# A six-stage transformer stack on one core: identity products at the start of three attentions, later settings, and the last stage's statistics and norms placed elsewhere

## The chip, the cores and the metric

One core of one Trainium2 chip runs the whole program as a single launch. The metric is the device time of that core in microseconds (us). TensorE is named PE in the rows, VectorE is DVE, ScalarE is ACT, GpSimd is POOL and SyncE is SP.

## The reference

`x` is 32 sequences of 128 positions and 256 features. Six blocks follow each other, each on the plain layer norm (mean and variance over the features, no weights) of the running `x`:

```
x = x + _L0_attn_ref(_layernorm(x), ...)               # rotary, causal attention, 16 heads of 16
x = x + _L0_xattn_ref(_layernorm(x), ctx_1024, ...)    # one head, softmax over 128 keys
x = x + _L0_ffn_ref(_layernorm(x), ...)                # router, best of 8 experts
x = x + _L1_attn_ref(_layernorm(x), ...)               # 16 heads, window of 64
x = x + _L1_xattn_ref(_layernorm(x), ctx_1024, ...)    # RMS norm of q and k, rotary, 16 heads
x = x + _L1_ffn_ref(_layernorm(x), ...)

def _L1_ffn_ref(x, clip_x, clip_down, w_gate, w_up, w_down):
    xq = _act_fake_quant(x, clip_x[0])     # scale = sigmoid(clip) * max|x| / 127, over all of x
    gate = xq @ fake_quant(w_gate).T
    up = xq @ fake_quant(w_up).T
    h = _act_fake_quant(silu(gate) * up, clip_down[0])
    return h @ fake_quant(w_down).T
```

The last block needs the largest normed value of the whole `x` before it can quantise any of it.

## The kernel before, in words

`x` stays in on-chip memory as `x_all`, 32 sequences (`B`) of a 128 by 256 tile. The stages are `l0a`, `l0x`, `l0f`, `l1a`, `l1x` and `l1f`; each is a block of five instruction streams, one for each engine, in an order written out by hand and joined by semaphores. A new stage begins when all engines have left the former one.

`l0a`, `l1a` and `l1x` are one function, `heads_attention`. `pipeline` calls `body(t, ...)` for t = 0 to 36; in turn t the engines do step XN (norm applied, turned by TensorE) of sequence t-1, step PR (projections of q, k and v) of t-2, QK (copies of q and k, by ScalarE) of t-3, SC (scores, softmax) of t-4 and PV (weighted values, output projection, addition to `x_all`) of t-5. Turns 0 to 3 only fill the pipeline: no scores yet. Turns 32 to 36 drain it: nothing is left of XN, then of PR, and so on. Matrix products are in 32 bits; for the most exact ones each operand is split into a high and a low part and three products are taken (`l0a_qk_bank`, `l0a_vm_bank`).

The norm of a sequence is made in four steps: on VectorE `bn_stats` and `bn_aggr` (mean and variance, `norm_statistics`, lines 127 and 129), on GpSimd variance plus epsilon and the power -1/2 (`norm_rstd`, 135 and 137), on VectorE the application (540, or 563 in `l0a`). VectorE clears the value buffer `v` and the buffer `neg_max_parts` in its turn 0 (lines 555 to 558); `v_ready` tells that it is done, which only the first writing of values waits for, in turn 2. In `l1a` the rows that the experts computed are gathered by GpSimd (`gather`, 761), one sequence at a time, four buffers deep, and VectorE adds them to `x_all` (`add_row`, 529) before that sequence's statistics.

`l1f` begins with a block that prepares weights and norms. SyncE loads three weight matrices; VectorE takes their scales (1625), ScalarE multiplies by the inverse (1571), VectorE clips (1618), ScalarE makes bfloat16 integers of them (1577), TensorE turns them (1590), ScalarE copies them out (1582), and TensorE spreads the last scale over a row (1595). Between these steps VectorE takes the statistics of all 32 sequences (`statistics`, 1612 and 1614), GpSimd makes `rstd` and `offset` in units of four sequences (1544 to 1553), ScalarE applies the 32 norms into `xn_all` (1561), and VectorE takes the largest magnitude of each unit (1642). At the end VectorE copies the spread row (1646) and the overall largest value goes through TensorE twice; then the next block starts.

## Time and profile before

| what | value |
|---|---|
| time, median of 3 runs | 1391.27 us (1390.51 to 1392.92) |
| the profiled execution's own time | 1388.47 us |
| its span in the trace | 1386.7 us |
| TensorE busy | 1186.3 us, 86% of the span |
| VectorE busy | 1102.7 us, 80% |
| ScalarE busy | 721.8 us, 52% |
| GpSimd busy | 627.3 us, 45% |
| `l0a` starts | 14.9 us |
| `l1a` starts, first gather | 596.5 us |
| `l1x` starts | 915.8 us |
| `l1f` starts | 1223.2 us, its first block ends at 1264.4 |

Busy time is a sum over stages. Start times of instructions say more here, since each stage hands over to the next at one moment: what makes a stage end sooner moves everything behind it.

### The profile page before, as it was taken

How to read it: one execution, taken by the hardware profiler on the slowest of the kernel's cores; microseconds unless marked ns; L12 is line 12 of the kernel's file. 1: busy time of each engine (PE TensorE's matmuls, PEld its weight loads, DVE VectorE, ACT ScalarE, POOL GpSimd, SP SyncE). 2: the span in 40 equal slices, each digit the busy share in tenths (PEclk: the TensorE clock that was granted, in tenths of full speed). 3: DMA queues.
4: the chain of work that ended last, by engine and by line, in shares of the span. 5: the costliest groups of instructions: out<-in, count | busy, mean ns of one | idle time of the engine just before them, and what ended most of it. 6: DMA issues, size and time to landing. Idle time of an engine off the chain costs nothing. (4 is left out here: it accounts for less than half of the span.)

```text
span 1386.7 us, 43560 instructions
## 1 busy us (share of the span) xinstructions
PE 1186.3 (86%) x15329; PEld 942.0 (68%) x15334; DVE 1102.7 (80%) x2813; ACT 721.8 (52%) x1740; POOL 627.3 (45%) x1042
## 2 busy tenths in 40 slices
PE   2899999997998677959999999968999999815856
PEld 2677777775887575747777777747888888713423
DVE  4788888873998786548888888758999999776987
ACT  1455555552443212224555455537777777657766
POOL 3677777764225672041222222135555555334419
PEclk9999999998999557989999999979999999966989
DMA  8999000000110114510000000000000000020003
GB/s 275 375 343 336 0 0 0 1 3 17 43 42 23 50 70 141 161 48 16 15 15 11 15 15 5 3 20 17 16 15 15 15 15 13 2 64 1 1 0 122
DMA packets 80783, 81.08 MB, mean 58 GB/s; under 512 B 5616, under 2 KB 77040, under 8 KB 80368
## 3 DMA queue, kind: packets, MB, share of 16 engines
q1 hardware_dynamic: 70704, 65.75, 14.6%
q0 software_dynamic: 3072, 8.39, 1.8%
q10 hardware_dynamic: 6912, 5.71, 1.2%
q8 instruction: 54, 0.88, 0.3%
q14 instruction: 41, 0.34, 0.1%
HBM read 31.87 MB, written 47.97 MB: 58 GB/s over the span
## 5 line engine op out<-in xcount | busy, mean ns | idle before, releaser
L498 DVE TENSOR_REDUCE l1x_neg_max<-l1x_scores 128x4 f32<-128x512 f32 x128 | 82.1, 683 | 19.4 <-PE l1x_scores L359 19.4
L498 DVE TENSOR_REDUCE l0a_neg_max<-l0a_scores 128x4 f32<-128x512 f32 x128 | 79.5, 683 | 20.2 <-PE l0a_scores L371 20.1
L807 POOL TENSOR_SCALAR_AFFINE_SELECT l0a_probs_t<-l0a_probs_t 128x512 f32<-128x512 f32 x128 | 95.3, 745 | 0.0
L135 POOL TENSOR_TENSOR l1a_var_eps<-l1a_mean_var,eps 128x1 f32<-128x1 f32 x32 | 6.1, 191 | 190.2 <-DVE l1a_mean_var L129 190.2
L794 POOL TENSOR_TENSOR l0a_by_sin<-l0a_qk,tables 128x256 f32<-128x256 f32 x64 | 57.2, 916 | 75.9 <-DVE l0a_qk L590 75.9
L498 DVE TENSOR_REDUCE l1a_neg_max<-l1a_scores 128x4 f32<-128x512 f32 x128 | 79.3, 680 | 5.6 <-PE l1a_scores L371 5.6
L513 DVE TENSOR_TENSOR l1a_probs_t<-l1a_probs_t,tables 128x512 f32<-128x512 f32 x128 | 82.3, 685 | 0.9 <-ACT l1a_probs_t L664 0.9
L664 ACT ACTIVATE l0a_probs_t<-l0a_scores 128x512 f32<-128x512 f32 x128 | 69.9, 614 | 21.7 <-PE l0a_scores L399 21.7
L664 ACT ACTIVATE l1a_probs_t<-l1a_scores 128x512 f32<-128x512 f32 x128 | 66.1, 603 | 21.8 <-PE l1a_scores L399 21.8
L794 POOL TENSOR_TENSOR l1x_by_sin<-l1x_qk,l_rope 128x256 f32<-128x256 f32 x64 | 45.0, 724 | 59.9 <-ACT l1x_qk L705 59.9
L664 ACT ACTIVATE l1x_probs_t<-l1x_scores 128x512 f32<-128x512 f32 x128 | 66.6, 637 | 1.3 <-PE l1x_scores L399 1.3
L317 PE MATMUL l1a_qk_bank<-l1a_xn_t,L_attn_w_in_sb 128*128 128x128 f32 x512 | 63.8, 279 | 1.4 <-ACT l1a_k_t L674 1.4
L317 PEld LDWEIGHTS l1a_qk_bank<-l1a_xn_t,L_attn_w_in_sb 128*128 128x128 f32 x512 | 61.0, 195 | 1.8 <-issue 1.8
L761 POOL DMA_INDIRECT l1a_row_in<-rows_out,slots x32 | 32.5, 1014 | 55.3 <-DMA rows_out<-l0f_y 49.3
L801 POOL TENSOR_TENSOR l1x_by_cos<-l1x_by_cos,l1x_by_sin 128x512 f32<-128x512 f32 x32 | 40.9, 1277 | 26.6 <-DVE l1x_by_cos L521 26.6
L693 ACT ACTIVATE l1a_o_wide<-l1a_o_bank 128x512 f32<-128x512 f32 x32 | 19.1, 597 | 64.6 <-PE l1a_o_bank L411 64.6
L1879 POOL TENSOR_TENSOR x_all<-x_all,l1f_addend 128x256 f32<-128x256 f32 (+1 forms) x32 | 35.2, 1132 | 35.9 <-DVE l1f_addend L1819 35.9
L693 ACT ACTIVATE l0a_o_wide<-l0a_o_bank 128x512 f32<-128x512 f32 x32 | 19.1, 598 | 58.1 <-PE l0a_o_bank L411 58.1
L713 ACT ACTIVATE l1a_neg_max_t<-l1a_vm_bank,tables 128x128 fp32r<-128x128 f32 x64 | 20.0, 363 | 55.7 <-PE l1a_vm_bank L391 55.7
L359 PEld LDWEIGHTS l1x_scores<-l1x_k_t,l1x_q_t 32*128 32x128 f32 x1024 | 31.5, 186 | 21.4 <-ACT l1x_probs_t L664 16.9
L359 PE MATMUL l1x_scores<-l1x_k_t,l1x_q_t 32*128 32x128 f32 x1024 | 37.6, 283 | 9.0 <-ACT l1x_probs_t L664 8.8
L1188 PE MATMUL l0f_router_bank<-L_router_sb,l0f_xn_t 128*128 128x8 f32 x128 | 32.7, 366 | 14.1 <-ACT l0f_xn_t L1360 14.1
(400 smaller groups left out, 3974.4 us busy)
## 6 DMA issues: line engine op xcount, KB each, us to landing
rows_in<-zeros SPq DMA_DIRECT2D x16, 2048.0 KB, 17.3
l0f_xn<-rows_in SPq DMA_DIRECT2D x39, 128.0 KB, 2.3
rows_out<-l0f_y ACTq DMA_DIRECT2D x39, 128.0 KB, 1.8
l0x_c_t<-in_ctx_t SPq DMA_DIRECT2D x32, 128.0 KB, 2.1
l1x_c_t<-in_ctx_t SPq DMA_DIRECT2D x32, 128.0 KB, 2.1
out<-x_all SPq DMA_DIRECT2D x8, 512.0 KB, 2.9
x_all<-in_x SPq DMA_DIRECT2D x1, 3584.0 KB, 13.2
L_experts_sb<-in_L_experts SPq DMA_DIRECT2D x1, 2048.0 KB, 10.9
```

The lines of the kernel that those rows point to most:

```text
L317: last = pe.matmul(qk_bank[:, f * S:(f + 1) * S], w_in[:, c, f * P:(f + 1) * P], xn_t[:, par, c, :], start=c == 0, stop=c == KC - 1)
L359: last = pe.matmul(score_banks[g][:, j * S:(j + 1) * S], q_t[strip, par, c, :], k_t[strip, par, half, c, :], start=j == 0, stop=True, skip ...
L498: dve.tensor_reduce(neg_max[:, g, :], score_banks[g][:].rearrange("p (j s) -> p j s", j=4), axis=AX.X, op=ALU.max, negate=True).then_inc(m ...
L513: dve.tensor_tensor(probs_t[:, g, :, :], probs_t[:, g, :, :], keep[:, None, :].broadcast_to([P, 4, S]), ALU.min).then_inc(zeroed, 1)
L664: act.activation(probs_t[:, g, :, :].rearrange("p j s -> p (j s)"), score_banks[g][:], ACT.Exp).then_inc(exp_done, 1)
L693: act.activation(o_wide[:], o_bank[:], ACT.Copy).then_inc(o_wide_done, 1)
L761: pool.indirect_dma_start(row_in[:, b % 4, :], None, rows_out, bass.IndirectOffsetOnAxis(ap=slots[:, b:b + 1], axis=0)).then_inc(row_loade ...
L794: last = pool.tensor_tensor(dst[:, :, :, f, :], src[:, :, :, 1 - f, :], sin[:, :, f, :][:, :, None, :].broadcast_to([P, 2, H, HD // 2]), A ...
L801: pool.tensor_tensor(by_cos[:], by_cos[:], by_sin[:], ALU.add).then_inc(turned, 1)
L807: pool.affine_select(probs_t[:, g, :, :], probs_t[:, g, :, :], [[0, 4], [1, S]], ALU.is_ge, 0.0, base=0, channel_multiplier=-1).then_inc(z ...
L1188: last = pe.matmul(router_bank[:, 0:E], xn_t[:, b % 2, c, :], w_router[:, c, :], start=c == 0, stop=c == KC - 1)
L1879: pool.tensor_tensor(seq(x, n), seq(x, n), addend[:, s, :], ALU.add).then_inc(x_done, 1)
```

## The change

The change has five parts.

1. `keep_busy(n)` issues n products of the 128 by 128 identity with itself into the fourth scores bank, which is not in use yet. They stand in turns 1, 2 and 3 of the three attentions: in `l0a` 6, then 4, 8 and 4, then 6; in `l1a` 26, then 4 and 4; in `l1x` 6, then 4 and 6. That is 28, 34 and 16, together 78.
2. VectorE's clearing of `v` and `neg_max_parts` (`values_ready`) goes from turn 0 to turn 2: in `l1x` to its start, in `l0a` behind the third sequence's statistics, in `l1a` behind `next_norm`.
3. GpSimd issues the third gather of `l1a` ahead of the first `norm_rstd`.
4. The statistics of 21 sequences for `l1f` are taken by VectorE in `l1x`'s turns 32 to 36, at three places of a turn: behind `o_n`, behind `o_t` and behind the addition to `x_all`. They are kept in a tile (`by_row`) that shares its place with `slots` and `gates` of the earlier stages.
5. In `l1f` VectorE starts with the 11 statistics that are left, in one piece. Its magnitudes are spread between the clips, and it applies the last eight norms itself, which ScalarE did before.

```diff
+DRAIN_PLACES = ((0, 2, 1), (0, 2, 1), (2, 2, 1), (2, 2, 4), (0, 2, 0))
+DRAIN_STATS = sum(map(sum, DRAIN_PLACES))
...
+            def keep_busy(n):
+                for _ in range(n):
+                    pe.matmul(score_banks[HG - 1][:, 0:P], k.ident[:], k.ident[:], start=True, stop=True,
+                              skip_group_check=True)
+
...
             def body(t, phase, live):
+                filling = isinstance(t, int) and t < SC
+                if filling and t == XN:
+                    keep_busy(6 if rotated else 26)
+                if filling and t == PR:
+                    keep_busy(4)
...
                     project_v(t - PR, (phase - PR) % 2)
+                if filling and t == PR:
+                    keep_busy(8 if x_split else 6 if late else 4)
+                if filling and t > PR and x_split:
+                    keep_busy(6)
...
                     turn_qk(t - PR)
+                    if filling and t == PR:
+                        keep_busy(4)
...
+            def late_statistics(t, place):
+                if late_stats is None or not isinstance(t, int) or t < B:
+                    return
+                for _ in range(DRAIN_PLACES[t - B][place]):
+                    b = next(spare)
+                    dve.wait_ge(x_done, b + 1)
+                    dve.bn_stats(norm.stats[:, b % 2, :], x[:, b, :])
+                    dve.drain()
+                    dve.bn_aggr(late_stats[:, b, :], norm.stats[:, b % 2, :])
...
                 gather(0)
                 gather(1)
+                gather(2)
                 norm_rstd(pool, norm, k, 0, 0)
-                gather(2)
                 gather(3)
...
-                    pool.wait_ge(mean_done, U * u + U)
+                    waits(pool, mean_done, U * u + U - DRAIN_STATS)
...
-                norms(3 * B // 4, B)
...
-                statistics(0, B // 2)
+                statistics(DRAIN_STATS, B)
...
-                statistics(B // 2, 3 * B // 4)
...
+                magnitudes(0, 2)
                 clip(0, "gate")
                 clip(1, "up")
-                statistics(3 * B // 4, B)
+                magnitudes(2, 4)
                 clip(2, "down")
...
+                for b in range(3 * B // 4, B):
+                    dve.wait_ge(rstd_done, b // U + 1)
+                    dve.tensor_scalar(xn_all[:, b // U, b % U * D:(b % U + 1) * D], x[:, b, :],
+                                      mean_var[:, b, 0:1], rstd[:, b:b + 1], ALU.subtract, ALU.mult
+                                      ).then_inc(last_xn_done, 1)
+                magnitudes(4, UNITS)
```

VectorE at the start of `l0a`, before the change, from the first memset to the first use of the projections (`l0a_qk`):

```order
L555 MEMSET l0a_neg_max_parts 128x128
L556 MEMSET l0a_v 128x2048
L558 MEMSET l0a_v 128x64
L127 BN_STATS l0a_stats<-x_all 128x6
L129 BN_AGGR l0a_mean_var<-l0a_stats 128x2
L563 TENSOR_SCALAR l0a_xn<-x_all,l0a_mean_var,l0a_rstd 128x256
...
L590 TENSOR_TENSOR l0a_qk<-l0a_qk_bank,L_attn_bias_sb 128x512
```

The same stretch of VectorE in the changed kernel:

```order
L131 BN_STATS l0a_stats<-x_all 128x6
L133 BN_AGGR l0a_mean_var<-l0a_stats 128x2
L599 TENSOR_SCALAR l0a_xn<-x_all,l0a_mean_var,l0a_rstd 128x256
...
L585 MEMSET l0a_neg_max_parts 128x128
L586 MEMSET l0a_v 128x2048
L588 MEMSET l0a_v 128x64
L628 TENSOR_TENSOR l0a_qk<-l0a_qk_bank,L_attn_bias_sb 128x512
```

The three memsets stood ahead of the first statistics and now stand directly ahead of the first reading of the projections.

TensorE at the start of `l1a`, before (`l1a_turn_bank` receives the turned norms, `l1a_qk_bank` and `l1a_vm_bank` the projections):

```order
L285 MATMUL l1a_turn_bank<-tables,l1a_xn 128x128 x4
L317 MATMUL l1a_qk_bank<-l1a_xn_t,L_attn_w_in_sb 128x128 x8
L335 MATMUL l1a_vm_bank<-L_attn_w_in_sb,l1a_xn_t 128x256 x2
L285 MATMUL l1a_turn_bank<-tables,l1a_xn 128x128 x2
L317 MATMUL l1a_qk_bank<-l1a_xn_t,L_attn_w_in_sb 128x128 x8
```

The same in the changed kernel; the rows from `tables` alone are the identity products:

```order
L280 MATMUL l1a_scores<-tables 128x128 x26
L294 MATMUL l1a_turn_bank<-tables,l1a_xn 128x128 x2
L280 MATMUL l1a_scores<-tables 128x128 x4
L294 MATMUL l1a_turn_bank<-tables,l1a_xn 128x128 x2
L326 MATMUL l1a_qk_bank<-l1a_xn_t,L_attn_w_in_sb 128x128 x8
L344 MATMUL l1a_vm_bank<-L_attn_w_in_sb,l1a_xn_t 128x256 x2
L280 MATMUL l1a_scores<-tables 128x128 x4
L294 MATMUL l1a_turn_bank<-tables,l1a_xn 128x128 x2
```

34 products were added, 26 of them ahead of the first turned norm.

ScalarE in the first block of `l1f`, before:

```order
L1561 ACTIVATE l1f_xn_all<-x_all,l1f_offset,l1f_rstd 128x256 x16
L1571 ACTIVATE l1f_gate_raw<-l1f_gate_raw,l1f_gate_inverse 128x256 x6
L1571 ACTIVATE l1f_up_raw<-l1f_up_raw,l1f_up_inverse 128x256 x6
L1571 ACTIVATE l1f_down_raw<-l1f_down_raw,l1f_down_inverse 128x704 x2
L1561 ACTIVATE l1f_xn_all<-x_all,l1f_offset,l1f_rstd 128x256 x8
L1577 ACTIVATE l1f_gate_ints<-l1f_gate_raw 128x1536
L1577 ACTIVATE l1f_up_ints<-l1f_up_raw 128x1536
L1577 ACTIVATE l1f_down_ints<-l1f_down_raw 128x1408
L1561 ACTIVATE l1f_xn_all<-x_all,l1f_offset,l1f_rstd 128x256 x8
L1582 ACTIVATE l1f_gate_t<-l1f_turn 128x704 x2
```

And in the changed kernel, from the second group of norms on:

```order
L1603 ACTIVATE l1f_xn_all<-x_all,l1f_offset,l1f_rstd 128x256 x8
L1619 ACTIVATE l1f_gate_ints<-l1f_gate_raw 128x1536
L1619 ACTIVATE l1f_up_ints<-l1f_up_raw 128x1536
L1619 ACTIVATE l1f_down_ints<-l1f_down_raw 128x1408
L1623 ACTIVATE l1f_gate_t<-l1f_turn 128x704
```

The last eight norms are gone from between the integers and the copies; VectorE has them now, behind its third clip.

## Rows read from the trace of the kernel before

**Rows 1.** Busy us by engine in chosen stretches, then granted TensorE clock and DMA share

```profile
29.00:35.00 6.00, 4.75 (x16) 3.65 (x14) 1.64 (x5) 1.50 (x4) 1.76 (x4) 0.50 1.02 405
597.00:608.00 11.00, 2.73 (x12) 2.36 (x13) 6.04 (x15) 0.77 (x2) 7.43 (x12) 0.50 0.22 61
914.00:926.00 12.00, 6.07 (x22) 4.62 (x21) 5.12 (x12) 3.44 (x7) 3.61 (x8) 0.50 0.16 45
1223.00:1264.00 41.00, 7.04 (x43) 4.89 (x43) 35.82 (x95) 30.92 (x57) 15.62 (x34) 0.50 0.17 53
```

**Rows 2.** Timeline, start of l0a: start us, length us, engine, line, [idle before]

```profile
15.51 1.76 DVE L556 MEMSET l0a_v<- 128x2048 f32 x1 [0.37 <-issue]
...
23.13 1.05 PE L298 MATMUL l0a_qk_bank<-L_attn_w_in_low,l0a_xn_t 128*128 128x512 f32 x2
...
25.08 0.69 DVE L590 TENSOR_TENSOR l0a_qk<-l0a_qk_bank,L_attn_bias_sb 128x512 f32<-128x512 f32 x1 [2.75 <-PE l0a_qk_bank L298]
...
31.95 1.06 PE L298 MATMUL l0a_qk_bank<-L_attn_w_in_low,l0a_xn_t 128*128 128x512 f32 x2
...
50.84 0.62 PE L298 MATMUL l0a_qk_bank<-L_attn_w_in_low,l0a_xn_t 128*128 128x512 f32 x2
```

**Rows 3.** Timeline, start of l1a; the last row is of the gathers' tile

```profile
600.62 0.19 POOL L135 TENSOR_TENSOR l1a_var_eps<-l1a_mean_var,eps 128x1 f32<-128x1 f32 x1 [1.85 <-DVE l1a_mean_var L129]
...
603.94 0.66 PE L285 MATMUL l1a_turn_bank<-tables,l1a_xn 128*128 128x128 f32 x2 [10.54 <-DVE l1a_xn L540]
...
606.41 3.16 PE L317 MATMUL l1a_qk_bank<-l1a_xn_t,L_attn_w_in_sb 128*128 128x128 f32 x16
...
610.53 0.38 ACT L745 ACTIVATE l1a_v<-l1a_vm_bank 128x256 f32<-128x256 f32 x1 [3.50 <-PE l1a_vm_bank L335]
...
616.82 1.95 PE L317 MATMUL l1a_qk_bank<-l1a_xn_t,L_attn_w_in_sb 128*128 128x128 f32 x16
...
DMA to landing us min/median/max: 2.7/2.8/4.7
```

**Rows 4.** Timeline, start of l1x

```profile
919.38 0.66 PE L285 MATMUL l1x_vm_bank<-tables,l1x_xn 128*128 128x128 f32 x2 [4.36 <-DVE l1x_xn L540]
...
922.10 1.92 PE L303 MATMUL l1x_qk_bank<-L_xattn_w_in_sb,l1x_xn_t 128*128 128x256 f32 x4
...
928.86 1.03 PE L303 MATMUL l1x_qk_bank<-L_xattn_w_in_sb,l1x_xn_t 128*128 128x256 f32 x4
```

**Rows 5.** Timeline, VectorE in the drain of l1x

```profile
1208.32 0.42 DVE L653 TENSOR_TENSOR x_all<-l1x_o_bank,x_all 128x256 f32<-128x256 f32 x1 [1.22 <-PE l1x_o_bank L454]
...
1214.81 0.42 DVE L626 COPY l1x_o_t<-l1x_o_bank 128x256 f32<-128x256 f32 x1 [1.50 <-PE l1x_o_bank L427]
...
1219.57 0.26 DVE L595 RECIPROCAL l1x_share<-l1x_o_bank 128x16 f32<-128x16 f32 x1 [2.69 <-PE l1x_o_bank L420]
```

**Rows 6.** Timeline, first block of l1f

```profile
1223.21 0.43 DVE L1612 BATCH_NORM_STATS2 l1f_stats<-x_all 128x6 f32<-128x256 f32 x1 [0.32 <-PEq L842]
...
1225.74 0.20 POOL L1544 TENSOR_TENSOR l1f_var_eps<-l1f_mean_var,eps 128x4 f32<-128x4 f32 x1 [2.00 <-DVE l1f_mean_var L1614]
...
1232.32 1.75 DVE L1625 TENSOR_REDUCE l1f_gate_scale<-l1f_gate_raw 128x6 f32<-128x1536 f32 x1
...
1243.91 2.07 ACT L1561 ACTIVATE l1f_xn_all<-x_all,l1f_offset,l1f_rstd 128x256 f32<-128x256 f32 x4 [1.09 <-POOL l1f_offset L1553]
...
1247.38 2.07 ACT L1561 ACTIVATE l1f_xn_all<-x_all,l1f_offset,l1f_rstd 128x256 f32<-128x256 f32 x4 [1.40 <-POOL l1f_offset L1553]
...
1251.11 9.10 DVE L1642 TENSOR_REDUCE l1f_seq_max<-l1f_xn_all 128x4 f32<-128x1024 f32 x8
...
1253.38 4.03 ACT L1561 ACTIVATE l1f_xn_all<-x_all,l1f_offset,l1f_rstd 128x256 f32<-128x256 f32 x8
...
1261.05 0.42 DVE L1646 COPY l1f_down_row<-l1f_row_bank 128x256 f32<-128x256 f32 x1 [0.84 <-PE l1f_row_bank L1595]
```

**Rows 7.** Line 540, durations in ns, min/median/max

```profile
L540 DVE TENSOR_SCALAR l1x_xn<-x_all,l1x_mean_var,l1x_rstd x32: 344/1315/1324, 918.9 to 1180.7; 128x256 f32 x24, 128x256 f32<-128x256 f32 x8
```

More of the change, by code:

```diff
@@ L550, in _, with values_ready @@
                 norm_statistics(dve, norm, k, x, 0, 0)
+            spare = iter(range(DRAIN_STATS))
+            def late_statistics(t, place):
[7 more added lines that the diff above has]
+                    dve.bn_aggr(late_stats[:, b, :], norm.stats[:, b % 2, :])
+            def values_ready():
+                dve.memset(neg_max_parts[:].bitcast(F32), 0.0)
+                dve.memset(v[:], 0.0).then_inc(v_ready, 1)
+                dve.wait_ge(v_ready, 1)
+                dve.memset(v[:, :, :, HD:HD + 1], 1.0).then_inc(v_ready, 1)
             def body(t, phase, live):
                 par, xp = phase % 2, (phase - XN) % 2
-                if isinstance(t, int) and t == 0:
-                    dve.memset(neg_max_parts[:].bitcast(F32), 0.0)
-                    dve.memset(v[:], 0.0).then_inc(v_ready, 1)
-                    dve.wait_ge(v_ready, 1)
-                    dve.memset(v[:, :, :, HD:HD + 1], 1.0).then_inc(v_ready, 1)
+                first_values = isinstance(t, int) and t == PR
+                if first_values and late:
+                    values_ready()
                 if not ahead and live(XN):
@@ L570, in body @@
                     norm_statistics(dve, norm, k, x, t, par)
+                if first_values and not ahead:
+                    values_ready()
                 if live(SC):
@@ L600, in body @@
                                       ).then_inc(o_n_done, 1)
+                    late_statistics(t, 0)
                 if live(PR) and late:
@@ L610, in body @@
                     next_norm(t, phase, live)
+                    if first_values:
+                        values_ready()
                 if live(PR) and rotated and not late:
@@ L626, in body @@
                     dve.tensor_copy(o_t[:].rearrange("p c t -> p (c t)"), o_tp).then_inc(o_t_done, 1)
+                    late_statistics(t, 1)
                 if live(PR) and rotated and not late:
@@ L653, in body @@
                     dve.tensor_tensor(seq(x, b), out_p, seq(x, b), ALU.add).then_inc(x_done, 1)
+                    late_statistics(t, 2)
                 if live(SC) and keep is not None:
@@ L1424, in unit, with quantised_ffn @@
     return x[:, bass.ds(u, 1)].rearrange("p a n -> p (a n)")
-def quantised_ffn(nc, name, x, k, w_gate, w_up, w_down, clips, out, loads):
+def quantised_ffn(nc, name, x, k, mean_var, w_gate, w_up, w_down, clips, out, loads):
     with ExitStack() as ctx:
@@ L1479, in quantised_ffn @@
             stats = sb("stats", [P, 2, 6], F32, part)
-            mean_var = sb("mean_var", [P, B, 2], F32, part)
             var_eps = sb("var_eps", [P, B], F32, part)
@@ L1634, in _, with magnitudes @@
                 step(dve.reciprocal(sig[:], exps[:]))
-                statistics(B // 2, 3 * B // 4)
+                def magnitudes(first, last):
+                    for u in range(first, last):
+                        if u < 3 * UNITS // 4:
+                            dve.wait_ge(xn_done, U * u + U)
+                        else:
+                            dve.wait_ge(last_xn_done, U * (u + 1 - 3 * UNITS // 4))
+                        dve.tensor_reduce(seq_max[:, U * u:U * u + U],
+                                          xn_all[:, u, :].rearrange("p (s d) -> p s d", d=D), axis=AX.X,
+                                          op=ALU.max, apply_absolute_value=True).then_inc(xn_maxed, 1)
+                magnitudes(0, 2)
                 clip(0, "gate")
                 clip(1, "up")
-                statistics(3 * B // 4, B)
+                magnitudes(2, 4)
                 clip(2, "down")
-                for u in range(UNITS):
-                    dve.wait_ge(xn_done, U * u + U)
-                    dve.tensor_reduce(seq_max[:, U * u:U * u + U],
-                                      xn_all[:, u, :].rearrange("p (s d) -> p s d", d=D), axis=AX.X,
-                                      op=ALU.max, apply_absolute_value=True).then_inc(xn_maxed, 1)
+                for b in range(3 * B // 4, B):
[4 more added lines that the diff above has]
+                magnitudes(4, UNITS)
                 dve.wait_ge(row_done, 1)
@@ L1933, in decoder @@
         clips = sb("clips", [P, 2])
+        by_row = sb("by_row", [P, 2 * B])
+        slots, gates = by_row[:, 0:B].bitcast(U32), by_row[:, B:2 * B]
+        final_mean_var = by_row[:].rearrange("p (b n) -> p b n", n=2)
         x_loaded = [sem("x_loaded0"), sem("x_loaded1")]
@@ L1964, in decoder @@
             row_loaded = [sem(f"row_loaded{i}") for i in range(4)]
-            slots = big("slots", [P, B], U32)
-            gates = big("gates", [P, B])
             rows_in = nc.dram_tensor("rows_in", (ROWS, D), F32, kind="Internal").ap()
@@ L2145, in decoder @@
                             w["L1_xattn_w_out"], batch_rope=l1_rope, ctx_t=a["ctx_t"],
+                            late_stats=final_mean_var,
                             loads=[(halved["L1_xattn_w_in"], 2 * KC), loaded["L1_xattn_w_out"]])
-        quantised_ffn(nc, "l1f", x, k, a["w_gate"], a["w_up"], a["w_down"], clips, out, [])
+        quantised_ffn(nc, "l1f", x, k, final_mean_var, a["w_gate"], a["w_up"], a["w_down"], clips, out, [])
 PI_PARTS = [6.28125, float(np.float32(0.0019350051879882812)),
```

6 lines of the change are left out of this document (3 added, 3 removed).

## Prediction, written before the changed kernel ran

> **What bounds the kernel now.** I read the windows first, for the granted clock where an attention fills its pipeline; then the timeline at the four places that the change touches; then the waits in brackets there. In the steady turns nothing changes, so a head start gained in a fill should last to the end of its stage, and each stage hands it on.
>
> In the fills TensorE mostly runs at 1.2 GHz: granted 0.50 from 29 to 35 us, 597 to 608 and 914 to 926, after stretches in which it stood idle [rows 1]. Two 512-column products take 1.06 us there against 0.62 later [rows 2]; the eight products of the first q and k take 3.16 against 1.95 [rows 3]; four of 256 columns 1.92 against 1.03 [rows 4]. At the very start of `l0a` the same pair takes 1.05 [rows 2], so it is at half clock too. What is late there is the norm: TensorE waited 10.54 us for the first normed tile of `l1a` and 4.36 for that of `l1x` [rows 3, 4], and VectorE's big memset of 1.76 us stands ahead of it [rows 2].
>
> In `l1f`'s first block (1223 to 1264) VectorE is busy 35.8 of 41 us and ScalarE 30.9 [rows 1]. ScalarE's stream ends it: norms, scaling, integers, eight more norms (4.03 us), copies, and only behind the first copies can TensorE turn the last weights and spread the row for which VectorE waits at 1261.05 [rows 6]. VectorE had finished its eight magnitudes 0.84 us before.
>
> **Part by part, `l1f` first.** Three things leave ScalarE's stream. GpSimd stood 2.00 us for the first four statistics [rows 6]; those are ready now, and it is held only by its own memsets, so the first norm comes 1.9 us sooner. ScalarE's two waits of 1.09 and 1.40 us [rows 6] go, as GpSimd can run ahead from stored statistics: 2.5. The eight norms go: 1253.38 to 1257.31 by the rows, 3.9 of the 4.03 [rows 6]. Sum 8.3 us.
>
> Does VectorE then end it? Sixteen statistics filled 1223.21 to 1232.32 [rows 6], 0.57 each. Eleven end at 1229.5; scales and small steps take 6.9 as before (1236.4); two magnitudes at 9.10/8 = 1.14 (1238.7); two clips, one magnitude pair and the third clip bring it to 1243.5; eight norms at the 0.34 that line 540 takes at its fastest [rows 7] end at 1246.3; four magnitudes at 1250.9. TensorE's row would be there at 1261.0 - 8.3 = 1252.7. VectorE stays 1.8 us ahead: hidden. If the norms take more than 0.57 each it is no longer so.
>
> **The drain of `l1x`.** The 21 statistics cost 21 x 0.57 = 12 us of VectorE. They stand in its waits: pairs in 1.22 and 1.50, one in about 1.0, four in 2.69 [rows 5]. A pair needs 1.14 in 1.22, so the margin is thin; behind it wait the addition to `x_all` and thus TensorE's next weighted values. Bounds: 0 if all fit, 12 if none does. The row says nearly 0; I take 0.2 us of loss. Last stage and drain: 8.1.
>
> **`l0a`.** The stage starts at 14.9 us and the big memset ends at 17.3 [rows 2], ahead of the first statistics; moving the memsets brings the first norms forward 2.4 us. They now stand ahead of the first reading of the projections, which waited 2.75 us [rows 2]: VectorE would reach it at 22.5 instead of 25.08, so 2.6 are won if the projection is done by then, and 1.6 if it is still at half clock. The second projection, three pairs, is 3 x (1.06 - 0.62) = 1.3 shorter at full clock. The turns of q and k and the first masks give 0.7. 4.6 in all; bounds 2.0 (no clock) and 5.2.
>
> **`l1a`.** The first mean is there at 600.6, GpSimd needs 0.9 us for `rstd` and VectorE 0.4 for the norm; without the memset ahead of it the tile can be turned at 602.0 instead of 603.94 [rows 3], 1.9 sooner. GpSimd had waited 1.85 us for that mean [rows 3]; the third gather, about a microsecond, now lies in that wait, costs nothing there and brings its row 2.6 us forward. The 26 products, at 1.95/8 = 0.244 us [rows 3], take 6.3 of the 10.54 us that TensorE stood, so they end before the norm. The first q and k are then 1.2 us shorter. But the memsets come out behind the fourth row's statistics, about 606.9 to 609.3, and ScalarE's first copy of the values, at 610.53 [rows 3], waits for them. So of 3.1 won only 1.1 passes. Bounds: 0.4 and 2.0. The low one is the gather: one landing took 4.7 us against a median of 2.8 [rows 3]; if it is the fourth row's again, the memsets start that much later.
>
> The Trainium skill (SBUF — State Buffer, "Who interferes with whom") says that GpSimd is shut out of descriptor writing while VectorE runs a form that uses both of its ports, so a gather can look slow for that reason. The landing row agrees in kind. With 4.7 again for the fourth row, `l1a` would give 0.4 in place of 1.1.
>
> **`l1x`.** The first norm is no longer behind the memset: 1.4 sooner. But the clock is low there after the drain of `l1a`, and the six products at twice 0.244 take 2.9 us from 915.8, to 918.7; the first turn was at 919.38 [rows 4]. That leaves 0.7. The first q and k projection is some 1.4 us shorter at full clock (its first four products alone 1.92 to 1.03 [rows 4]), and one later half-clock stretch at 930 should go, 0.4. I take 2.4; bounds 1.0 and 3.5, because where the clock falls next may shift and `l1x` has no products from turn 3 on.
>
> **The sum.** 8.1 + 4.6 + 1.1 + 2.4 = 16.2 us. Made against the profiled execution's own 1388.5 it is 1372.3. That execution lies 2.8 under the median of the runs, 1391.3; the result is a median, so 1391.3 - 16.2 = 1375 us. 0.2% is 2.8 us, about what a measurement of this kernel can tell from no change.
>
> **Rivals.**
>
> *The products don't hold the clock.* It rises no sooner; settings, gather and last stage stand. `l0a` 2.0, `l1a` 0.7, `l1x` 0.7, last stage 8.1: 11.5 us, 1380. For it: in `l0a` TensorE still idles 1.6 us ahead of the first turned q and k. Against: the filled stretches leave less idle time than the steady ones at full clock do. Chance 0.15.
>
> *The products run at half clock ahead of work.* 26 x 0.49 = 12.7 us from about 594.5 ends at 607.2, where the first turn of `l1a` stood at 603.94: 3.3 later. `l0a` and `l1x` give about 0.5 each. Then 8.1 + 1.0 - 3.3 = 5.8, 1385.5. For it: granted 0.50 from 597 on [rows 1]. Against: TensorE then stood idle; in the changed kernel it goes on within about a microsecond. Chance 0.07.
>
> *VectorE ends the last stage.* In `l1x` line 540 takes 1.3 us in the median and 0.34 at its fastest [rows 7]; the long ones run beside GpSimd's work. Eight at 1.3 end VectorE's stream at 1258.7 instead of 1250.9, so of 8.3 only 61.05 - 58.7 = 2.3 is left: 10.2 in all, 1381. It needs GpSimd busy from 1243 on; its chains of 2.3 us a unit would end at 1241.7. Chance 0.06.
>
> The same section of the Trainium skill says that the second to issue fully blocks when VectorE's two-port form meets a GpSimd instruction. The median of line 540 agrees. By it the norms would be slow only if GpSimd's chains ran that late.
>
> *Slower: the products are not covered.* What decides is the wait in which each group of products lies. If none lay in idle time, 78 x 0.244 = 19.0 us would exceed the 16.2 at full clock: 2.8 slower, 1394; at half clock 22 slower. The point is 0.21 us uncovered for each of the 78. Against it stands the wait of 10.54 us [rows 3], in which a third of them lie. Chance 0.03.
>
> *The statistics don't hide.* The change then doesn't do what it says: the drain grows by their 12 us, which leaves 16.2 - 12 = 4 us, 1387; with a fill that gives nothing either it is no change. The drain's waits speak against it [rows 5]. Chance 0.03.
>
> **How the numbers follow.** Forecast (gain 13 to 19) 0.66; the five rivals 0.15, 0.07, 0.06, 0.03 and 0.03. Adding the high bounds of the terms (8.3 + 5.2 + 2.0 + 3.5 = 19) gives 1372, the low ones of the fills (8.1 + 2.0 + 0.4 + 1.0 = 11.5) 1380. The range takes 1370 to 1382, with 1.5 us for the spread of the runs; it holds the forecast, the first rival and most of the third. Faster 0.95, same 0.02, slower 0.03: slower is the uncovered products, same most of the last rival.
>
> **What would show it.** Granted clock 1.00 in `l1a`'s first turns and the first q and k near 1.95 us; the first turned norm of `l1a` about 601.9 less what `l0a` gave. Each stage's start against before: `l0x` 4.6 sooner, `l1a` the same 4.6, `l1x` 5.7, `l1f` 7.9, and the end of `l1f`'s first block 16.2. The drain at its old length, VectorE's eight norms at about 0.34, a wait for TensorE ahead of the copied row. I would be wrong if the clock falls inside the filled turns, if ScalarE's copy of the values in `l1a` waits longer for VectorE, or if VectorE has no wait at the end of `l1f`'s first block.

## The result

The changed kernel takes 1377.18 us, median of 4 runs (1375.71 to 1378.96), against 1392.1 (1390.51 to 1395.62) for the kernel before on the same chip: ratio 0.9892, 95% interval 0.9873 to 0.9912, so 14.9 us or 1.1% faster. A second series gave 1376.28 against 1390.43, ratio 0.9899 (0.9885 to 0.9913). The profiled execution took 1376.25 us, span 1374.5, mean granted clock 0.932 (before: 1386.7 and 0.923). The spans differ by 12.2 us only, as the profiled execution of before was a fast one among its runs.

How many microseconds sooner than before each point of the program comes, by the start of the instruction named:

| Point | before, us | after, us | sooner |
|---|---|---|---|
| `l0x` starts | 338.4 | 333.9 | 4.5 |
| `l1a` starts (first statistics) | 599.9 | 595.7 | 4.2 |
| `l1a`, first copy to `o_t` | 630.9 | 627.6 | 3.3 |
| `l1a`, last copy to `o_t` | 912.5 | 910.8 | 1.6 |
| `l1x` starts | 915.8 | 914.2 | 1.6 |
| `l1x`, first copy to `o_t` | 951.3 | 946.6 | 4.7 |
| `l1x`, last copy to `o_t` | 1220.8 | 1216.3 | 4.6 |
| `l1f` starts | 1223.2 | 1218.6 | 4.6 |
| `l1f`'s first activation scale | 1263.1 | 1249.2 | 13.9 |
| first addend of `l1f`'s output | 1346.2 | 1333.2 | 13.0 |
| last addend | 1381.0 | 1369.8 | 11.2 |
| end of the span | 1386.7 | 1374.5 | 12.2 |

Each line of the table is a difference of two single profiles.

The stage to look at is `l1a`: it was to add a microsecond and took 2.6 away. The windows that answer to [rows 1], with the last turn of `l1a` as 904:914 (columns as there):

```profile
590.00:596.00 6.00, 5.38 (x33) 5.41 (x34) 0.82 (x2) 0.00 (x0) 2.94 (x3) 0.72 0.22 67
596.00:606.00 10.00, 7.63 (x63) 7.10 (x61) 6.79 (x19) 1.25 (x4) 7.53 (x12) 1.00 0.22 60
606.00:616.00 10.00, 8.35 (x78) 6.97 (x78) 3.60 (x10) 2.96 (x9) 1.75 (x3) 0.83 0.07 20
904.00:914.00 10.00, 5.81 (x42) 3.56 (x42) 2.94 (x7) 0.60 (x1) 0.00 (x0) 0.54 0.00 0
916.00:922.00 6.00, 6.00 (x40) 5.90 (x40) 4.13 (x10) 2.69 (x6) 3.36 (x7) 0.79 0.13 35
1218.00:1249.00 31.00, 6.93 (x43) 4.86 (x43) 27.50 (x58) 26.45 (x49) 13.69 (x34) 0.51 0.21 70
```

The clock is full from 596 to 606, where it had been half, but it is down again for part of 606 to 616 (0.83).

**The start of `l0a`**, timeline of the changed kernel, answering to [rows 2]:

```profile
20.84 1.76 DVE L586 MEMSET l0a_v<- 128x2048 f32 x1 [0.38 <-issue]
...
21.10 0.63 PE L307 MATMUL l0a_qk_bank<-L_attn_w_in_low,l0a_xn_t 128*128 128x512 f32 x2
...
22.71 0.65 DVE L628 TENSOR_TENSOR l0a_qk<-l0a_qk_bank,L_attn_bias_sb 128x512 f32<-128x512 f32 x1
...
29.14 0.63 PE L307 MATMUL l0a_qk_bank<-L_attn_w_in_high,l0a_xn_low 128*128 128x512 f32 x2
```

The big memset now runs in the time of the projection instead of ahead of the first statistics, a pair of products takes 0.63 where it took 1.05, and VectorE reads the projection at 22.71 with no wait, 2.4 us sooner.

**The start of `l1a`**, answering to [rows 3]:

```profile
590.62 7.67 PE L280 MATMUL l1a_scores<-tables 128*128 128x128 f32 x52 [1.44 <-PEq L1454]
...
597.63 0.42 DVE L560 TENSOR_SCALAR l1a_xn<-x_all,l1a_mean_var,l1a_rstd 128x256 f32<-128x256 f32 x1 [0.81 <-POOL l1a_rstd L141]
...
600.55 1.95 PE L326 MATMUL l1a_qk_bank<-l1a_xn_t,L_attn_w_in_sb 128*128 128x128 f32 x16
...
603.49 1.76 DVE L586 MEMSET l1a_v<- 128x2048 f32 x1 [0.38 <-issue]
...
605.52 0.38 ACT L788 ACTIVATE l1a_v<-l1a_vm_bank 128x256 f32<-128x256 f32 x1 [4.38 <-DVE l1a_v L588]
...
607.05 2.97 PE L326 MATMUL l1a_qk_bank<-l1a_xn_t,L_attn_w_in_sb 128*128 128x128 f32 x16 [2.58 <-ACT l1a_k_t L717]
609.81 1.78 PE L344 MATMUL l1a_vm_bank<-L_attn_w_in_sb,l1a_xn_t 128*128 128x256 f32 x4
```

The 26 products (two records each) end just as the first norm is there (VectorE makes it from 597.63 to 598.05): they took 7.67 us, where the prediction reckoned 6.3 at full clock, as the first of them ran at half clock (0.72 granted from 590 to 596). The first q and k take 1.95. Then ScalarE stands 4.38 us for VectorE's memsets; its copies of q and k are queued behind that copy of the values, and TensorE stands 2.58 us. The next q, k and values then run at half clock: 2.97 and 1.78 where the kernel before took 2.02 and 1.03 for the same work. No gather of this stage took over 3.2 us to land, where one had taken 4.7.

**The start of `l1x`**, answering to [rows 4]:

```profile
914.33 2.90 PE L280 MATMUL l1x_scores<-tables 128*128 128x128 f32 x12 [0.94 <-PEq L885]
917.02 0.63 PE L294 MATMUL l1x_vm_bank<-tables,l1x_xn 128*128 128x128 f32 x2
...
919.08 1.03 PE L312 MATMUL l1x_qk_bank<-L_xattn_w_in_sb,l1x_xn_t 128*128 128x256 f32 x4
```

The six products take 2.90 us, at half clock, and the first turned norm stands right behind them, 0.7 us sooner after the stage's start than before. The four products of the first q and k take 1.03 instead of 1.92.

**The last turn of `l1a`**, first of the kernel before, then of the changed one:

```profile
908.65 1.08 PE L411 MATMUL l1a_o_bank<-l1a_probs_t,l1a_v 128*32 128x128 f32 x32 [1.72 <-DVE l1a_probs_t L513]
...
910.52 0.66 PE L420 MATMUL l1a_o_bank<-tables,l1a_o_wide 128*128 128x128 f32 x4 [0.80 <-ACT l1a_o_wide L693]
```

```profile
905.46 1.93 PE L420 MATMUL l1a_o_bank<-l1a_probs_t,l1a_v 128*32 128x128 f32 x32 [1.72 <-DVE l1a_probs_t L533]
...
908.19 1.11 PE L429 MATMUL l1a_o_bank<-tables,l1a_o_wide 128*128 128x128 f32 x4 [0.80 <-ACT l1a_o_wide L736]
...
910.11 0.69 PE L436 MATMUL l1a_o_bank<-tables,l1a_o_n 128*128 128x128 f32 x2 [0.81 <-DVE l1a_o_n L636]
```

The same products at half clock. From the copy to `o_t` of the turn before to that of the last turn it is 8.71 us, where it was 7.15.

**The drain of `l1x` and `l1f`'s first block**, answering to [rows 5, 6]:

```profile
1210.25 0.42 DVE L667 COPY l1x_o_t<-l1x_o_bank 128x256 f32<-128x256 f32 x1 [0.35 <-PE l1x_o_bank L436]
...
1215.02 0.26 DVE L633 RECIPROCAL l1x_share<-l1x_o_bank 128x16 f32<-128x16 f32 x1 [0.40 <-PE l1x_o_bank L429]
...
1219.25 0.20 POOL L1586 TENSOR_TENSOR l1f_var_eps<-by_row,eps 128x4 f32<-128x4 f32 x1
...
1221.19 7.97 ACT L1603 ACTIVATE l1f_xn_all<-x_all,l1f_offset,l1f_rstd 128x256 f32<-128x256 f32 x16 [2.35 <-POOL l1f_offset L1595]
...
1235.39 4.03 ACT L1603 ACTIVATE l1f_xn_all<-x_all,l1f_offset,l1f_rstd 128x256 f32<-128x256 f32 x8
...
1239.19 2.67 DVE L1693 TENSOR_SCALAR l1f_xn_all<-x_all,by_row,l1f_rstd 128x256 f32<-128x256 f32 x8
1241.78 4.59 DVE L1682 TENSOR_REDUCE l1f_seq_max<-l1f_xn_all 128x4 f32<-128x1024 f32 x4
...
1247.09 0.43 DVE L1698 COPY l1f_down_row<-l1f_row_bank 128x256 f32<-128x256 f32 x1 [0.72 <-PE l1f_row_bank L1636]
```

In the drain VectorE's wait of 1.50 us has shrunk to 0.35, that of 2.69 to 0.40, and the two statistics behind `o_t` take the place of the 1.22; none of its own work is later. GpSimd waits for no mean, ScalarE's sixteen norms run without a gap, the eight norms on VectorE take 0.33 each, and VectorE waits 0.72 us for TensorE's row.

### The profile page after: what moved, and what is told of

The parts are those of the page before. It is cut to its first block and busy times, and to the rows that moved or that the text cites. A ratio compares the mean times of both kernels' runs of the same rounds, so it can differ in the third digit from the quotient of the medians.

```text
span 1374.5 us, 43878 instructions
## 1 busy us (share of the span) xinstructions
PE 1203.9 (88%) x15485; PEld 959.5 (70%) x15490; DVE 1107.2 (81%) x2821; ACT 718.6 (52%) x1732; POOL 625.6 (46%) x1042
## 5 line engine op out<-in xcount | busy, mean ns | idle before, releaser
L804 POOL DMA_INDIRECT l1a_row_in<-rows_out,by_row x32 | 32.2, 1007 | 55.6 <-DMA rows_out<-l0f_y 49.6
```

Of the source, the lines that this page charges most:

```text
L804: pool.indirect_dma_start(row_in[:, b % 4, :], None, rows_out, bass.IndirectOffsetOnAxis(ap=slots[:, b:b + 1], axis=0)).then_inc(row_loade ...
```

## Experiments

Each is given by its edit against the changed kernel, or against `e3_values_first` where it says so. Ratios are to the kernel before, run on the same chip.

**The last stage's part alone.** `keep_busy` makes no products, the memsets stand at turn 0, the gather order is the old one (not all lines are shown).

```
-                for _ in range(n):
+                for _ in range(0):
...
+                if isinstance(t, int) and t == 0:
+                    values_ready()
```

> Only the last stage's part of the change is kept: statistics in l1x's drain, last eight norms on VectorE. No products, old settings, old gather order. If the last stage is worth what the trace after shows (the first block of l1f 9.3 us shorter, the drain no longer): 9 us under the kernel before, about 1383. If VectorE ended the last stage, or the statistics did not hide, or if part of that gain only came with the sooner clock: 2 to 6 under it. First block of l1f from 41.0 to about 31.5 us.

Measured 1384.46 us against 1390.43: ratio 0.9954 (0.9941 to 0.9967), 6.0 us (4.6 to 8.2 by the interval). In its profile the first block lasts 30.5 us from ScalarE's first instruction to the activation scale (1228.4 to 1258.9), against 39.9 before: 9.4 won. But every earlier stage of that execution, which the edit leaves as before, was later than in the profile of before, 5.2 us by the start of `l1f`. The block's gain is shown. The whole gained less than the 9 us that I expected: behind the block 2.1 us of the gain went again (4.2 us sooner than before at the activation scale, 2.1 at the last addend), as 1.7 us did in the changed kernel, and 9.4 less 2.1 lies between 4.6 and 8.2. So what is lost there does not come from the products.

**No identity products.** Only the first of the edits above.

> The changed kernel with none of the 78 identity products; settings, gather order and last stage stay. Theory: the products hold TensorE's clock and are worth about 3.7 us (l0a 2.5, l1x 1.7, l1a near nothing as the values' memsets end that fill): 1381. Rival: the gain in the fills is from the settings alone, the products give nothing: 1377, like the changed kernel. The first q and k of l1a would take 3.16 us again instead of 1.95.

Measured 1381.96 (1377.91 to 1383.13), ratio 0.993 (0.9917 to 0.9944). `l0x` starts 2.1 us sooner than before, against 4.5 with products. The start of `l1a` there (timeline, TensorE):

```profile
603.77 3.15 PE L326 MATMUL l1a_qk_bank<-l1a_xn_t,L_attn_w_in_sb 128*128 128x128 f32 x16
606.75 1.03 PE L344 MATMUL l1a_vm_bank<-L_attn_w_in_sb,l1a_xn_t 128*128 128x256 f32 x4
...
610.22 2.02 PE L326 MATMUL l1a_qk_bank<-l1a_xn_t,L_attn_w_in_sb 128*128 128x128 f32 x16 [2.22 <-ACT l1a_k_t L717]
```

The first q and k are slow again, but the second are fast, and the fill of `l1a` wins 0.8 us, where the changed kernel lost 0.9. In this stage of the changed kernel the products did harm: the low clock left the first turn's work and came down on the second's, behind the wait for the values. In the fill of `l1x` they are worth 1.7 us (1.4 won without them, 3.1 with them). Over the whole program they are worth 4.3 us (0.993 against 0.9899 of the changed kernel in the same series, 0.0031 of 1390). In the profiles the difference is 5.8 us, and 2.5 of it lie where neither kernel has products: in the profile of `e2_no_products`, and in no other, the clock fell in the drain of `l1x`, which took that much longer:

```profile
1206.81 2.08 PE L463 MATMUL l1x_o_bank<-L_xattn_w_out_sb,l1x_o_t 128*128 128x256 f32 x4 [0.52 <-DVE l1x_o_t L667]
```

The same four products take 1.13 us in the changed kernel. No run tells whether this fall has to do with the products.

**The values' memsets ahead of the first gathered row.**

```
             if gathered is not None:
+                values_ready()
                 add_row(0, 0)
...
-                    if first_values:
+                    if first_values and gathered is None:
                         values_ready()
```

> The changed kernel, but in l1a VectorE clears v and sets its ones ahead of the first gathered row, where it waits 5.5 us for the row's landing anyway. Theory: the memsets behind the fourth statistics held ScalarE's first copy of the values and with it q and k, so TensorE stood 2.58 us and its clock fell at 607.9. Then that wait goes (2.1 us) and perhaps the 1.7 us at half clock with it: 1373.5 to 1375.3 against 1377.2. Rival: the l1a fill is ended by the rows' landings or GpSimd's rstd: no change, 1377. The x-add lead of l1a's first turn over the kernel before is 3.3 us in the changed kernel; it would be 5.4 or more.

Measured 1374.05 (1369.45 to 1375.46), ratio 0.9878 (0.9863 to 0.9894). Timeline:

```profile
590.76 1.76 DVE L568 MEMSET l1a_v<- 128x2048 f32 x1 [0.38 <-issue]
...
603.12 0.38 ACT L789 ACTIVATE l1a_v<-l1a_vm_bank 128x256 f32<-128x256 f32 x1 [2.33 <-PE l1a_vm_bank L344]
...
604.65 2.02 PE L326 MATMUL l1a_qk_bank<-l1a_xn_t,L_attn_w_in_sb 128*128 128x128 f32 x16 [0.52 <-ACT l1a_k_t L718]
606.51 1.03 PE L344 MATMUL l1a_vm_bank<-L_attn_w_in_sb,l1a_xn_t 128*128 128x256 f32 x4
```

TensorE stands 0.52 us instead of 2.58, and the second q, k and values are at full clock. `l1a`'s fill now wins 2.8 us (4.6 sooner at its start, 7.4 at its first `o_t`) where it lost 0.9: 3.7 in the trace, and 2.9 by the ratios of the same series (0.9878 against 0.9899; the two intervals just overlap, so it is the trace that shows it). The rival, that landings end this fill, falls.

**The changed kernel again.**

> The changed kernel once more, to see whether the clock falls at the same places in a second profile. In the first one l1a's last turn ran at half clock from 904.9 us on and lost 1.6 us against the kernel before. If the fall there is bound to the work: the same again, time 1377.2. If it is bound to a grid in time that the work meets by chance: the last turn of l1a may be 1.6 us shorter in this profile, and the runs of one kernel differ by 1 to 2 us for that reason.

Measured 1376.28 (1375.62 to 1377.60). The last turn of `l1a`:

```profile
905.78 1.94 PE L420 MATMUL l1a_o_bank<-l1a_probs_t,l1a_v 128*32 128x128 f32 x32 [1.72 <-DVE l1a_probs_t L533]
```

At half clock again, and every point of the table within 0.6 us of the first profile. But this does not bind the fall to the work: across the profiles, with the same code in that turn in all kernels but the last three, it varies. From each profile's timeline, us of the second q and k of `l1a`, and of its last turn (from copy to copy into `o_t`), then from that copy to the start of `l1x`:

| Kernel | second q, k | last turn | to `l1x` |
|---|---|---|---|
| before; `e1_last_stage_alone` | 2.02; 2.02 | 7.15; 7.53 | 3.34; 3.35 |
| changed; `e4_same_again` | 2.97; 2.68 | 8.71; 8.70 | 3.34; 3.35 |
| `e8_norms_back`; `e11_statistics_back` | 3.41; 3.44 | 7.85; 7.86 | 3.35; 3.35 |
| `e2_no_products` | 2.02 | 8.71 | 3.35 |
| `e3_values_first`; `e6_l1f_held` | 2.02; 2.02 | 8.71; 7.86 | 3.34; 3.34 |
| `e9_52_products`; `e10_l1a_unfilled` | 2.02; 2.02 | 7.71; 7.14 | 3.34; 3.24 |
| `e5_drains_held`; `e7_all`; `e12_all_and_output` | 2.02 each | 7.15; 7.15; 7.14 | 2.40; 2.40; 2.41 |

`e8` and `e11` have `l1a` exactly as the changed kernel has it, and `e6` as `e3`. So the last turn's 1.6 us are not fixed by the code of the stage; what decides between 7.15 and 8.71 these runs leave open. The slow second q and k follow the kernel: the four profiles with 26 products and late memsets have them (2.68 to 3.44), and no other. `e9_52_products` has the late memsets too, but with its first turn 5.9 us later TensorE waits only 0.52 us there, and its second q and k take 2.02: it takes the products and the long wait together.

**Products in the drains of `l1a` and `l1x`**, on top of `e3_values_first` (the second argument of `keep_busy` is the bank that it writes):

```
+                draining = fold is None and isinstance(t, int) and t >= B + PV - 2
+                if draining and not live(SC):
+                    keep_busy(5, qk_bank)
                 if live(PV):
                     weighted_values(t - PV, (phase - PV) % 4)
+                if draining:
+                    keep_busy(2, qk_bank)
...
+                if draining:
+                    keep_busy(2, qk_bank)
...
+                if draining:
+                    keep_busy(1, qk_bank)
```

> The kernel with the values' memsets first (median 1374.0), and identity products also in the waits of the last two turns of l1a and l1x (10 in the last turn, 5 in the one ahead of it). Theory: TensorE's waits there let its clock fall at 901 us, and the last turn of l1a (1.6 us) and the filling of l1x at half clock are what that costs; held, l1a's last turn is back at 8.0 us and the time is 1371 to 1372.5. Rival: the clock falls there whatever fills the waits, or the products delay the turn's own work: no change or slower, 1374 to 1376.

Measured 1371.06 (1368.17 to 1372.74), ratio 0.9848 (0.9835 to 0.9861). Timeline and windows:

```profile
900.74 1.08 PE L420 MATMUL l1a_o_bank<-l1a_probs_t,l1a_v 128*32 128x128 f32 x32 [0.60 <-DVE l1a_probs_t L542]
...
902.62 0.66 PE L429 MATMUL l1a_o_bank<-tables,l1a_o_wide 128*128 128x128 f32 x4 [0.15 <-ACT l1a_o_wide L746]
```

```profile
900.00:906.00 6.00, 4.59 (x54) 3.39 (x52) 1.79 (x5) 0.60 (x1) 0.00 (x0) 1.00 0.01 3
915.00:927.00 12.00, 7.67 (x75) 6.26 (x73) 9.62 (x20) 6.59 (x19) 10.04 (x19) 1.00 0.07 19
```

`l1a`'s last turn is at full clock to its end (2.40 to `l1x` where all kernels without products there take 3.24 to 3.35), and the fill of `l1x` then starts at it: `l1x` wins 3.8 us instead of 3.0. By the ratios 4 us, across two series. In the drain of `l1x`, where the clock had not fallen in the changed kernel, the products gave nothing and cost 0.5 us: the last turn takes 6.48 us from copy to copy into `o_t`, where it took 6.01 before. The five products ahead of the weighted values run past the point at which TensorE could go on.

**Products ahead of `l1f`'s turned units**, on top of `e3_values_first`:

```
+                    if t in (2, 3):
+                        for _ in range((12, 3)[t - 2]):
+                            pe.matmul(gate_banks[0][:, 0:P], k.ident[:], k.ident[:], start=True,
+                                      stop=True, skip_group_check=True)
```

> The kernel with the values' memsets first (median 1374.0), and 12 identity products in the 5.46 us for which TensorE waits ahead of l1f's first turned unit, 3 in the 1.2 us ahead of the second. Theory: the clock is at full speed when the two turned units run (1.97 and 1.94 us to 1.10 each) and the first gate and up products: 1.7 to 3.4 us, so 1370.6 to 1372.3. Rival: the clock rises too late for it, and the 12 products at 0.49 each (5.9 us) run over the wait: 0.4 to 1 us slower.

Measured 1371.11 (1369.32 to 1372.58), ratio 0.985 (0.9838 to 0.9863).

```profile
1246.26 5.46 PE L1735 MATMUL l1f_gate_bank<-tables 128*128 128x128 f32 x24 [1.40 <-PEq L1522]
1251.51 1.20 PE L1743 MATMUL l1f_x_turn<-tables,l1f_xn_all 128*128 128x128 f32 x8
...
1253.91 1.06 PE L1743 MATMUL l1f_x_turn<-tables,l1f_xn_all 128*128 128x128 f32 x8 [0.54 <-ACT l1f_x_ints_t L1797]
```

The turned units take 1.20 and 1.06 instead of 1.97 and 1.94, and the first gate and up products are at full clock: 1.0 us more than `e3_values_first` by the first hidden tile, 2.0 by the first addend. By the ratios (0.985 against 0.9878, across two series) it is 3.9.

**Both.**

> Values' memsets first, products in the drains of l1a and l1x and in front of l1f's turned units. If both theories hold, the sum: 1368 to 1371, faster than before and after. If the one gain moves where the clock falls next, less than the sum.

Measured 1369.22 (1365.53 to 1371.97), ratio 0.9831 (0.9818 to 0.9844): the sum of the two gains would be 0.982, which the interval holds too, so that they add to less is not shown. In its profile the clock fell at 929.7 in `l1x`'s fill, where `e5_drains_held` had no fall, and that fill won 3.1 us instead of 3.8.

**The last norms back on ScalarE.**

```
                                    ).then_inc(ints_done, 1)
+                norms(3 * B // 4, B)
...
-                for b in range(3 * B // 4, B):
```

> The changed kernel with the last eight norms of the last stage back on ScalarE, the rest as it is. By the prediction's sum they are 3.9 us of ScalarE's stream and VectorE has 1.8 us to spare when it takes them: 1377.2 + 3.9 = 1381. Rival: VectorE ends the first block in the changed kernel, so the move gave less: 1378 to 1379.5.

Measured 1379.91 (1379.44 to 1381.20), ratio 0.9914 (0.9901 to 0.9927), 2 to 3 us over the changed kernel (0.9914 against 0.9892 and 0.9899; the intervals overlap).

```profile
1242.85 4.02 ACT L1603 ACTIVATE l1f_xn_all<-x_all,l1f_offset,l1f_rstd 128x256 f32<-128x256 f32 x8
...
1250.52 0.42 DVE L1691 COPY l1f_down_row<-l1f_row_bank 128x256 f32<-128x256 f32 x1 [2.39 <-PE l1f_row_bank L1637]
```

ScalarE's eight norms stand in its stream again and VectorE waits 2.39 us at the end of the block, which lasts 34.5 us against 30.5: 3.9 in the trace, the term as forecast. The time alone lies between my two expectations; the trace decides for the first.

**Twice the products ahead of `l1a`'s first tile** (52 for 26).

> The changed kernel with 52 instead of 26 identity products ahead of l1a's first turned tile. What the products cost once their cover is gone: 26 more at 0.25 to 0.29 us are 6.5 to 7.7 us, from the 26's end at about 598 us on. If uncovered products go straight onto the path, the first turn of l1a comes some 6.5 us later, of which the values' memsets, which end that fill 4.4 us after the turns' own need, hide about 3: 3 to 5 us slower than the changed kernel, 1380 to 1382. Rival: a higher clock further on pays for them: 1377 to 1378.

Measured 1377.26, ratio 0.9885 (0.9867 to 0.9903): no change.

```profile
591.43 13.48 PE L280 MATMUL l1a_scores<-tables 128*128 128x128 f32 x104 [1.44 <-PEq L1454]
604.74 0.38 PE L294 MATMUL l1a_turn_bank<-tables,l1a_xn 128*128 128x128 f32 x2
...
610.51 2.02 PE L326 MATMUL l1a_qk_bank<-l1a_xn_t,L_attn_w_in_sb 128*128 128x128 f32 x16 [0.52 <-ACT l1a_k_t L717]
```

The 26 added products took 5.8 us (13.48 less 7.67) and the first turn came 5.9 us later against the stage's start. Yet the fill lost only 1.0 us more than in the changed kernel (1.9 for 0.9), since the values' memsets had ended it anyway and the second q and k are at full clock; and the last turn, 7.71 us instead of 8.70, gave 1.0 back. I had expected 3 to 5 us.

**No products in `l1a` alone**, on top of `e3_values_first`:

```
-                filling = isinstance(t, int) and t < SC
+                filling = isinstance(t, int) and t < SC and gathered is None
```

> The kernel with the values' memsets first (ratio to before 0.9878), without the 34 products of l1a alone. Theory: with the memsets out of the way TensorE's clock decides that fill, so the products are worth 1.5 to 3 us: ratio 0.989 to 0.990. Rival: the gain of 2.8 us that l1a's start shows came from the memsets' place alone: the same 0.9878. The first q and k would take 3.16 us instead of 1.95.

Measured 1375.01 (1373.39 to 1375.99), ratio 0.9874 (0.9856 to 0.9891), the same as with them.

```profile
601.31 3.62 PE L326 MATMUL l1a_qk_bank<-l1a_xn_t,L_attn_w_in_sb 128*128 128x128 f32 x16
```

```profile
904.39 1.08 PE L420 MATMUL l1a_o_bank<-l1a_probs_t,l1a_v 128*32 128x128 f32 x32 [1.72 <-DVE l1a_probs_t L533]
```

The fill wins 1.0 us instead of 2.8, so there the products are worth 1.8; the last turn takes 7.14 us for 8.71 and gives 1.6 back, a difference that the table above shows between kernels with the same `l1a` too (0.9). My expectation (0.989 to 0.990) held for the fill and not for the whole; 1.8 us are 0.0013, less than either interval.

**All statistics at the start of `l1f`** (`DRAIN_PLACES` all zero).

> The changed kernel with no statistics in l1x's drain: all 32 at the start of the last stage, the last eight norms still on VectorE. Theory: the drain hides them wholly, while in the last stage VectorE has only the 0.7 us by which it waits for TensorE: 21 x 0.57 = 12.0, less 0.7, so 11 us slower than the changed kernel, ratio 0.9975, and the drain of l1x no shorter. Rival: the drain pays for part of them, then less than 11: ratio 0.994 to 0.996.

Measured 1388.46, ratio 0.9968 (0.9956 to 0.998), 10 us over the changed kernel by the ratios.

```profile
1236.72 1.75 DVE L1666 TENSOR_REDUCE l1f_gate_scale<-l1f_gate_raw 128x6 f32<-128x1536 f32 x1
...
1257.72 0.41 DVE L1698 COPY l1f_down_row<-l1f_row_bank 128x256 f32<-128x256 f32 x1
```

`l1x` has as much of a head start at its first copy to `o_t` as at its end (5.0 us), as in the changed kernel (4.7 and 4.6), so its drain is not shorter without the statistics. The block of `l1f` takes 41.6 us against 30.5: 11.1 us, with no wait ahead of the copied row. The drain hid all 21 rows.

**All of it, and products in the output block**, on top of `e7_all`:

```
                 for t in range(UNITS):
+                    waits(pe, addend_done, U * (t - 2) + 1)
+                    for _ in range(14 if t == 0 else 3 if t > 3 else 0):
+                        pe.matmul(out_banks[t % 2][0][:, 0:P], k.ident[:], k.ident[:], start=True,
+                                  stop=True, skip_group_check=True)
                     pe.wait_ge(h_ints_done, 2 * t + 2)
```

> The kernel with the values' memsets first and products in both drains and ahead of l1f's turned units (ratio 0.9831), and products in the output block too: 14 ahead of its first unit, where TensorE waits 7.4 us, and 3 ahead of each unit from the fifth on, where it waits 1.3 to 1.6. Theory: the last 48 products of the output at half clock (9.85 us against 7.0) get shorter by 1 to 2.5 us: ratio 0.9815 to 0.9825. Rival: VectorE's clipping and scaling end that block until its last unit, and the clock falls there anyway: no change, 0.983.

Measured 1367.88 (1365.48 to 1369.42), ratio 0.982 (0.9803 to 0.9837): the lowest median of all, 24.5 us under the kernel before and 0.8% under the changed one (0.982 against the mean of 0.9892 and 0.9899). Against `e7_all` alone the intervals overlap. The last unit of the output, of the changed kernel and then of this one:

```profile
1364.84 4.97 PE L1920 MATMUL l1f_out<-l1f_down_t,l1f_h_ints 128*128 128x256 bf16 x24 [1.55 <-ACT l1f_h_ints L1909]
```

```profile
1354.47 3.52 PE L1938 MATMUL l1f_out<-l1f_down_t,l1f_h_ints 128*128 128x256 bf16 x24 [0.69 <-ACT l1f_h_ints L1923]
```

## Why the prediction was right, and the step that was not

1375 was forecast and 1377.2 measured; the range of 1370 to 1382 holds it, and none of the five rivals came. Four of the terms came by their mechanism; that of `l1a` did not, and that the sum still came so near is in part luck, as said at the end.

**`l0a`, 4.6: 4.5 in the trace.** The parts hold too: without products the stage gives 2.1, which was the bound of 2.0 for no clock.

**`l1a`, 1.1: -0.9 in the fill and -1.6 in the last turn.** This is the term that failed, sign and size. Its products cost more than reckoned (7.67 us for 6.3) and just fitted. Its step on the memsets held: they came out at 605.48, which is 609.7 in the old time less the 4.2 us of head start (609.3 was forecast), and the second q and k started 0.8 us sooner still (607.05 against 612.06). What it left out is what the wait does: TensorE stood 2.58 us there, and the work behind it went to half clock, 1.7 us (2.97 + 1.78 against 2.02 + 1.03). The text had named a fall inside the filled turns as what would make it wrong, and set the low bound at 0.4 without pricing it. `e3_values_first` takes the wait away, and the fill's loss goes; `e2_no_products` shows that without products the half-clock stretch lies in the first turn and the fill wins 0.8. The loss in the last turn was not thought of at all: nothing changes there in the code. The table under `e4_same_again` shows that it comes and goes with the same code in `l1a`. With products in those waits it came in none of three profiles (`e5_drains_held`, `e7_all`, `e12_all_and_output`); what decides where the clock falls stays open. The third part of the change, the earlier third gather, was issued at 594.89 instead of 601.66, so its row came the forecast 2.6 us sooner against the stage's start; no run takes it away alone, and its worth is not shown.

**`l1x`, 2.4: 3.0 to 3.1,** inside its bounds of 1.0 and 3.5. The steps are those of the forecast: six products at half clock (2.90 us, 2.9 reckoned), the first turned norm 0.7 sooner, the first q and k at full clock (1.03).

**The last stage, 8.3: 9.4** (39.9 to 30.5). The eight norms were 3.9, as `e8_norms_back` measured, and the first norm came 1.9 sooner. Of the 1.1 over the forecast, 0.8 is in small waits of ScalarE between its first sixteen norms, which are gone: 8.7 us from the first of them to the scaling before, 7.9 after. VectorE's reserve was 1.8 by forecast and 0.72 in the trace, for the same reason: TensorE's row came a microsecond sooner than reckoned.

**The drain of `l1x`, 0.2 of loss: 0.** 4.6 sooner on both its sides; `e11_statistics_back` puts the statistics' price at 11.1 us where nothing hides them, 11.3 (12.0 less 0.7) by the row.

**Not in the sum.** From the end of `l1f`'s first block on, 1.7 us of 13.9 went: 0.9 where the gate and up products now begin ahead of the clock's rise, 1.8 in the output, whose last unit took 4.97 us where one at full clock takes 3.52, with 1.0 back in what follows the last addend. `e1_last_stage_alone` lost 2.1 there. The forecast let a head start pass through unchanged.

**The rivals.** Products that don't hold the clock: 1380 was given for it, and 1382.0 is what the kernel without products takes. Products ahead of work at half clock: the first q and k at 1.95 exclude it. VectorE ending the last stage: its norms took 0.33 each; GpSimd's chains were over at 1234.3, before the first at 1239.19. The Trainium skill (SBUF — State Buffer, "Who interferes with whom") expects slow ones only beside GpSimd's instructions, and the trace agrees: 0.33 with none beside them. Uncovered products: with 26 more in `l1a` the kernel was not slower, as another wait ended that fill. Statistics that don't hide: the drain kept its length.

The total came out near the forecast partly by luck, since what `l1a` and the late blocks lost (3.7 and 1.7 us below their terms) was partly made up by `l1x` and the first block (0.7 and 1.1), and since the medians differ by more than the two profiled spans (14.9 against 12.2): the profile of before lay 3 to 4 us under its median, that of after 1. Profile against profile the forecast was 1372.3, made from the profiled execution of before, and the changed kernel's took 1376.25: 4 us off, which the medians hide.

## What to carry to other kernels

Identity products in TensorE's idle time are worth what the work behind them saves. Look at the next wait too: clear what else holds the chain behind it (here the memsets of the values), otherwise the low clock can move from one turn to the next. Reckon the products at half clock when TensorE has stood before them: 26 took 7.67 us and not 6.3. Where the clock has not fallen they give nothing, and past their wait they cost their time (0.5 us in the drain of `l1x`). Look for half-clock work in every fill, drain and hand-over at once, for part of a gain was given back further on (1.7 us behind `l1f`'s first block). Statistics or settings that only need finished data belong in waits that the timeline shows, and the row that shows the wait gives the margin: pairs of 1.14 us fitted in waits of 1.22.
